# Linear attention with a mixture of experts: the first phase's routing mask from the fourth value and index, ranks kept as 16-bit tables

## The edit

The mask is no longer the sum of four one-hots: an expert is in it if its biased logit is above the fourth largest, or equal to it and its index is not above the fourth index. That is one compare of the index row with the fourth index for all chunks (`upto`), then for each chunk two two-step instructions of 64 columns (`level`, `mask`). The column sum `mgrp` follows at once. The first phase no longer picks the ranks: ACT copies the whole rank table of the group (128 x 256) as 16-bit integers into `rank_a` or `rank_b`. In `route_first` the table is added to the experts' bases, and the one-hots made there pick base and rank together; `route_second` then only converts. TensorE waits for ACT's copy of a group's table ahead of the next rank matmuls.

```diff
--- before.py
+++ after.py
@@ -7,6 +7,7 @@
 F32R = mybir.dt.float32r
 BF16 = mybir.dt.bfloat16
 I32 = mybir.dt.int32
+I16 = mybir.dt.int16
 U32 = mybir.dt.uint32
 ALU = mybir.AluOpType
 ACT = mybir.ActivationFunctionType
@@ -36,7 +37,7 @@
 assert 2 * F == P
 SHARED_COLS = (slice(0, 2 * KD * 512), slice(2 * KD * 512, SW))
 GU = ((4, 5), (0, 1))
-LINKS = 9
+LINKS = 8
 WC = KD * 4 * P
 TAB = 2 * P + 2
 SLOTS = NSTEP + 3
@@ -98,7 +99,6 @@
             prod = sb("prod", [P, CH * TOPK, E])
             oh = sb("oh", [P, CH * TOPK, E], BF16)
             idxf = sb("idxf", [P, NT * TOPK])
-            rank = sb("rank", [P, NT * TOPK])
             posf = sb("posf", [P, CH * TOPK])
             iota_e = sb("iota_e", [P, E])
             base2 = sb("base2", [P, E])
@@ -106,13 +106,17 @@
             ps4 = sb("ps4", [P, NT])
             pi4 = sb("pi4", [P, NT])
             ecl = sb("ecl", [P, 2])
+            slot_of = sb("slot_of", [P, CH, E])
+            rank_a = sb("rank_a", [P, NT // 2, E], I16)
         we = [keep(f"we{i}", [P, 2, WE]) for i in range(2)]
         wd = [keep(f"wd{i}", [P, D]) for i in range(2)]
         sg = keep("sg", [P, 2 * P])
         hT = keep("hT", [P, P])
         ys = [keep(f"ys{i}", [P, 2, D]) for i in range(2)]
         with ExitStack() as st:
-            lc = sb_in(st)("lc", [P, NT, E])
+            sb = sb_in(st)
+            lc = sb("lc", [P, NT, E])
+            rank_b = sb("rank_b", [P, NT // 2, E], I16)
         with ExitStack() as st:
             sb = sb_in(st)
             xz = sb("xz", [P, BLK, 2 * KD, TB])
@@ -145,6 +149,8 @@
             i8 = sb("i8", [P, CH, 8], U32)
             mx = sb("mx", [P, CH])
             mask = sb("mask", [P, CH, E], BF16)
+            upto = sb("upto", [P, CH, E])
+            level = sb("level", [P, CH, E])
             mgrp = sb("mgrp", [P, E])
             macc = sb("macc", [P, E], BF16)
             tot_a = sb("tot_a", [P, E], I32)
@@ -228,6 +234,7 @@
         wgt_ready = sem("wgt_ready")
         mask_ready = sem("mask_ready")
         rank_mm = sem("rank_mm")
+        rank_kept = sem("rank_kept")
         macc_ready = sem("macc_ready")
         tot_mm = sem("tot_mm")
         etab_mm = sem("etab_mm")
@@ -316,6 +323,10 @@
 
         xz_back = xz_dram.rearrange("s (a i) b m -> s b i a m", i=TB)
 
+        def rank_rows(g):
+            half = NSB // 2
+            return (rank_a, rank_b)[g // half][:, (g % half) * CH:(g % half + 1) * CH, :]
+
         def tok(b):
             return slice(b * SB, (b + 1) * SB)
 
@@ -587,6 +598,8 @@
                 high(2)
                 gate(3)
                 high(3)
+                act.wait_ge(rank_mm, g + 1)
+                act.copy(rank_rows(g), bank[3][:, 0:CH * E].rearrange("p (c e) -> p c e", c=CH)).then_inc(rank_kept, 1)
                 if more:
                     rows_T(g + 1)
 
@@ -789,26 +802,28 @@
                 if more:
                     statistics(g + 1, q + (u + 1) // RING, (u + 1) % RING)
                 shared(1)
-                link(dve.tensor_tensor(oh[:], iota_e[:].unsqueeze(1).to_broadcast([P, CH * TOPK, E]),
-                                       idx.unsqueeze(2).to_broadcast([P, CH * TOPK, E]), ALU.is_equal))
+                last = idx.rearrange("p (c k) -> p c k", c=CH)[:, :, TOPK - 1:TOPK]
+                link(dve.tensor_tensor(upto[:], per_chunk(iota_e[:]), last.to_broadcast([P, CH, E]), ALU.is_le))
+                dve.nop(nofuse=True)
+                for c in range(CH):
+                    ins = dve.scalar_tensor_tensor(level[:, c, :], lgb[:, c, :], m8[:, c, TOPK - 1:TOPK], upto[:, c, :],
+                                                   ALU.is_ge, ALU.mult)
+                    link(ins) if c == CH - 1 else None
+                dve.nop(nofuse=True)
+                for c in range(CH):
+                    ins = dve.scalar_tensor_tensor(mask[:, c, :], lgb[:, c, :], m8[:, c, TOPK - 1:TOPK], level[:, c, :],
+                                                   ALU.is_gt, ALU.max)
+                ins.then_inc(mask_ready, 1)
+                dve.wait_ge(mask_ready, g + 1)
+                link(dve.tensor_reduce(mgrp[:], mask[:].rearrange("p c e -> p e c"), AX.X, ALU.add))
                 shared_low(0)
                 shared_low(1)
                 shared(2)
-                dve.nop(nofuse=True)
-                with nc.allow_low_precision(reason="counts below 256 are exact"):
-                    dve.tensor_reduce(mask[:], oh[:].rearrange("p (c k) e -> p c e k", k=TOPK), AX.X, ALU.add).then_inc(mask_ready, 1)
                 shared_low(2)
                 shared(3)
                 shared_low(3)
 
                 dve.wait_ge(rank_mm, g + 1)
-                rk = bank[3][:, 0:CH * E].rearrange("p (c e) -> p c e", c=CH)
-                oh4 = oh[:].rearrange("p (c k) e -> p c k e", k=TOPK)
-                prod4 = prod[:].rearrange("p (c k) e -> p c k e", k=TOPK)
-                link(dve.tensor_tensor(prod4, oh4, rk.unsqueeze(2).to_broadcast([P, CH, TOPK, E]), ALU.mult))
-                dve.nop(nofuse=True)
-                link(dve.tensor_reduce(rank[:, bass.ds(g * CH * TOPK, CH * TOPK)], prod[:], AX.X, ALU.add))
-                link(dve.tensor_reduce(mgrp[:], mask[:].rearrange("p c e -> p e c"), AX.X, ALU.add))
                 dve.tensor_tensor(macc[:], macc[:], mgrp[:], ALU.add).then_inc(macc_ready, 1)
                 assert n[0] == LINKS, n
                 if more:
@@ -877,15 +892,17 @@
                 idx = idxf[:, q * CH * TOPK:(q + 1) * CH * TOPK]
                 n = side(dve.tensor_tensor(oh[:], iota_e[:].unsqueeze(1).to_broadcast([P, CH * TOPK, E]),
                                            idx.unsqueeze(2).to_broadcast([P, CH * TOPK, E]), ALU.is_equal))
+                if q == 0:
+                    dve.wait_ge(rank_kept, NSB)
+                n = side(dve.tensor_tensor(slot_of[:], rank_rows(q), per_chunk(base2[:]), ALU.add))
                 dve.wait_ge(side_step, n)
-                choose(base2[:].unsqueeze(1).unsqueeze(1).to_broadcast([P, CH, TOPK, E]))
+                choose(slot_of[:].unsqueeze(2).to_broadcast([P, CH, TOPK, E]))
 
             def route_second(q):
                 dve.wait_ge(side_step, routing_ops[0])
                 n = side(dve.tensor_reduce(posf[:], prod[:], AX.X, ALU.add))
                 dve.wait_ge(side_step, n)
-                dve.tensor_tensor(pos[:, q * CH:(q + 1) * CH, :].rearrange("p t k -> p (t k)"), posf[:],
-                                  rank[:, q * CH * TOPK:(q + 1) * CH * TOPK], ALU.add).then_inc(pos_ready, 1)
+                dve.tensor_copy(pos[:, q * CH:(q + 1) * CH, :].rearrange("p t k -> p (t k)"), posf[:]).then_inc(pos_ready, 1)
                 choose(lc[:, q * CH:(q + 1) * CH, :].unsqueeze(2).to_broadcast([P, CH, TOPK, E]))
 
             def route_third(q):
@@ -1103,6 +1120,7 @@
 
                 pe.wait_ge(mask_ready, g + 1)
                 pe.wait_ge(macc_ready, g + 1)
+                pe.wait_ge(rank_kept, g)
                 for c in range(CH):
                     o = bank[3][:, c * E:(c + 1) * E]
                     pe.matmul(o, upper[:], mask[:, c, :], start=True, stop=False)
@@ -1240,6 +1258,7 @@
 
             def total_counts():
                 pe.wait_ge(macc_ready, NSB + 1)
+                pe.wait_ge(rank_kept, NSB)
                 pe.matmul(bank[3][:, CH * E:CH * E + E], ones_bf[:], macc[:], start=True, stop=True).then_inc(tot_mm, 1)
 
             def expert_table():
```

## The computation

```python
xn = layernorm(x)
x + lightning_attn(xn) + moe(xn)      # 16 heads of 128, decayed linear attention, gated, RMS-normed

def moe(xn):                          # E = 64 experts, F = 64, top 4 of 64; two shared experts of 256
    logits = flat @ router_w                              # flat: [4096, 256]
    scores = softmax(logits)
    _, topk_idx = top_k(logits + router_bias, 4)
    topk_scores = take_along_axis(scores, topk_idx)
    topk_scores = topk_scores / topk_scores.sum(-1)
    comb = zeros(n, E).at[:, topk_idx].set(topk_scores)
    routed = einsum("ne,nef,efd->nd", comb, silu(flat @ wg) * (flat @ wu), wd)
    shared = (silu(flat @ swg) * (flat @ swu)) @ swd
    return routed + shared
```

## Where the time went without the edit

| | |
|---|---|
| time, median of 3 | 1886.6 us (1884.63 to 1887.48) |
| the profiled execution's own time | 1880.75 us |
| its span | 1878.0 us |
| TensorE matmul busy | 1782.8 us (95%) |
| VectorE busy | 1227.3 us (65%) |
| ACT busy | 706.9 us (38%) |
| GpSimd busy | 580.0 us (31%) |
| the chain that ended last | PE 86%, DVE 5%, unknown queue 4%, issue 3%, ACT 1% |

### One profiled run, no edit

How to read it: one execution, slowest core, us unless ns; L and a number is a source line. 1 busy time by engine, 2 the same in 40 slices (tenths; PEclk the granted TensorE clock), 3 DMA queues, 4 the chain that set the end, 5 groups by cost and what they waited for, 6 DMA issues and landing times.

```text
span 1878.0 us, 34315 instructions
## 1 busy us (share of the span) xinstructions
PE 1782.8 (95%) x12213; PEld 1583.0 (84%) x12213; DVE 1227.3 (65%) x2463; ACT 706.9 (38%) x1331; POOL 580.0 (31%) x794
## 2 busy tenths in 40 slices
PE   6999888888879999999999999999999999999998
PEld 5887777777768888888888888888999999999997
DVE  7888565655646565665666656657777777776566
ACT  4333222323334444444444444443334333334332
POOL 2331333333334333333333333323323223210001
PEclk9999998898989999999999999999999999999999
DMA  6566321121225767667676676742222222120013
GB/s 219 209 224 220 115 76 57 57 74 57 73 64 184 222 198 220 201 205 214 206 218 206 199 219 201 220 143 82 77 71 68 74 63 85 51 79 1 1 49 109
DMA packets 194873, 249.37 MB, mean 133 GB/s; under 512 B 27281, under 2 KB 161937, under 8 KB 194705
## 3 DMA queue, kind: packets, MB, share of 16 engines
q1 hardware_dynamic: 150032, 138.09, 24.8%
q0 software_dynamic: 32256, 83.93, 13.7%
q10 hardware_dynamic: 12416, 25.17, 3.6%
HBM read 135.92 MB, written 111.17 MB: 132 GB/s over the span
## 4 chain that ended last, share of the span: by engine, by line
PE 86%; DVE 5%; another core or an unknown queue 4%; issue 3%; ACT 1%; DMA 0%; POOL 0%; DVEq 0%; ACTq 0%; POOLq 0%
PE bank L1166 7%; PE bank L1146 6%; PE bank L1167 6%; PE bank L1168 6%; PE bank L1207 6%; PE bank L1148 6%; PE bank L1147 6%; PE bank L1190 6%; PE bank L1210 6%; PE bank L1198 5%; PE bank L1230 5%; PE bank L1238 3%; PE bank L1219 3%; PE bank L1221 3%; PE bank L1220 3%
## 5 line engine op out<-in xcount | busy, mean ns | idle before, releaser
L520 POOL DMA_DIRECT2D xsT<-rows_turned x384 | 209.1, 551 | 333.3 <-PE bank L1230 195.5
L1166 PE MATMUL bank<-wh,xh 128*128 128x256 f32 x1024 | 311.0, 304 | 0.0
L614 ACT ACTIVATE kv<-bank 128x512 f32<-128x512 f32 x256 | 152.8, 597 | 405.4 <-PE bank L1168 315.0
L1168 PE MATMUL bank<-wh,xl 128*128 128x256 f32 x1024 | 288.5, 282 | 0.0
L1167 PE MATMUL bank<-wl,xh 128*128 128x256 f32 x1024 | 288.2, 281 | 0.0
L958 DVE SCALAR_TENSOR_TENSOR state<-state,hc,bank 128x128 f32<-128x128 f32 x448 | 155.8, 348 | 99.2 <-PE bank L1198 52.1
L1210 PE MATMUL bank<-qp,state 128*128 128x128 f32 x960 | 192.3, 283 | 23.7 <-DVE state L958 19.8
L529 POOL DMA_INDIRECT yk<-slot_y,pos x128 | 127.5, 996 | 282.5 <-DVE xr L930 234.0
L1146 PE MATMUL bank<-xh,wh 128*128 128x512 f32 x512 | 210.2, 411 | 1.8 <-issue 1.8
L1207 PE MATMUL bank<-sm,kv 128*128 128x128 f32 x1024 | 198.6, 282 | 10.9 <-DVE sm L944 9.9
L1148 PE MATMUL bank<-xh,wl 128*128 128x512 f32 x512 | 204.4, 399 | 4.1 <-issue 4.1
(11 more groups left out here) (162 smaller groups left out, 3650.4 us busy)
## 6 DMA issues: line engine op xcount, KB each, us to landing
slot_x<-zeros ACTq DMA_DIRECT2D x8, 3072.0 KB, 9.9
we<-wexp_in SPq DMA_DIRECT2D x192, 128.0 KB, 2.4
xs<-slot_x SPq DMA_DIRECT2D x96, 256.0 KB, 3.7
rows_turned<-xz POOLq DMA_DIRECT2D x96, 256.0 KB, 2.8
xsT<-rows_turned POOLq DMA_DIRECT2D x384, 64.0 KB, 2.7
slot_y<-ys SPq DMA_DIRECT2D x96, 256.0 KB, 2.8
wd<-wdown_in SPq DMA_DIRECT2D x192, 64.0 KB, 2.5
raw<-wqkv_in SPq DMA_DIRECT2D x16, 384.0 KB
```

Source lines behind the costliest of these rows:

```text
L520: pool.dma_start(xsT[q % 2][b * TB:(b + 1) * TB, :, :, :].rearrange("p a k j -> p a (k j)"), xz_back[q % 2, b]).then_inc(xsT_loaded[q % 2] ...
L614: act.activation(kv[i % 2][:, 2 * half:2 * half + 2, :].rearrange("p c n -> p (c n)"), bank[half][:], ACT.Silu).then_inc((k_silu, v_silu)[ ...
L1166: pe.matmul(dst, lh, rh, start=(k == 0), stop=False)
L1168: mm = pe.matmul(dst, ll, rh, start=False, stop=(k == KD - 1))
```

## Measured

New time over old: 1.0081, so slower.

The changed kernel takes 1899.6 us (1894.5 to 1903.7) against 1884.4 us of the kernel before in the same sessions: ratio 1.0081, 95% interval 1.0068 to 1.0093, slower by about 15 us, which is 0.8%. The forecast was 1889.0 us, no change that counts, with 1880 to 1895 us as its range.

A forecast was written before the change was run, and what follows sets the result against it. TensorE was taken to bound the first phase, with VectorE's stretch to the third low part deciding its waits. 1886.6 + 1.5 (down-matmul waits) + 0.9 (table sums in the slots) = 1889.0 us; range 1880 to 1895 us.

The forecast's parts named there:

- its price of TensorE's wait: First phase, down matmuls: TensorE waits for the third low part 0.15 to 0.2 us later, +1.5 us over eight groups.
- the stretch on VectorE: First phase, second gated product to third low part: what counts for TensorE, 5.20 us before and 5.35 after.
- The 8.1 us ahead of the rank matmuls: TensorE's wait for VectorE's mask, all eight groups: goes away, but TensorE then waits at the down matmuls instead.
- The wait for ACT's rounding: Ahead of the third low part: the mask reduction no longer hides ACT's rounding of the third product, 0.69 us.
- the small instructions: VectorE's new mask block: twice four small instructions at 0.61 us each four, priced by the four MAX8.
- two low parts and a product: VectorE, behind the new mask block: two low parts and the third gated product take 2.1 us.
- The forecast's own way to slower: Small two-operand instructions cost twice a MAX8, some 0.6 us a group, slots pay in full: about 1895 us; slower 0.33.
- The sum: The forecast's addition over first phase and routing slots: 1886.6 + 1.5 + 0.9 = 1889.0 us, no change that counts.
- ACT's copy: First phase: ACT's copy of the ranks falls into its idle time; no cost counted.
- The table sum: Eight routing slots: 256 columns, 0.41 us each, at most +3.3 us, mostly covered, counted as +0.9.
- VectorE's work at the end of the group: Product and reduction after the rank matmuls leave VectorE; nobody waits for VectorE there, so no gain counted.

## Review

### Why the prediction was wrong

The main cause of the measured outcome is TensorE's clock. The change makes TensorE idle for about 2 us in one piece in each group of the first phase (17.3 us in eight), and 0.4 to 1.3 us after it starts again the granted clock falls to 0.5 (1.2 GHz instead of 2.4) for some 3.4 us. Down matmuls and transposes that took 3.00 us took 4.56 us. Over eight groups that is about 12 us of the 16.4 us by which the phase ends later. With the idle time filled with useless matmuls, and VectorE's work unchanged, the clock stayed at full speed, the phase ended 12.2 us earlier, and the kernel took 1883.7 us instead of 1899.6. The forecast added 2.4 us to the time of the kernel before; 15.2 us were measured. The step that failed is its price of TensorE's wait: the length of the wait alone, with nothing for the clock behind it.

- That TensorE bounds the phase, and that what counts is the stretch on VectorE from the second gated product to the third low part (`shl` of `ft` 2, which the down matmuls need), was right. In the changed kernel TensorE's waits, 17.3 us, end with that low part (another 0.4 us do not). The 8.1 us ahead of the rank matmuls went away as foreseen and were not won. The wait for ACT's rounding ahead of that low part, no longer hidden, was foreseen too: 0.69 us in the forecast, 0.68 us measured.
- The size of that stretch was off. The forecast had 5.35 us after 5.20 before; it is 5.79. The term that failed is the small instructions: four two-operand instructions of 64 columns were put at 0.61 us, by four MAX8 of 64 columns, and took 1.02 and 0.87 us (mean 305 and 288 ns for one). Together that is 0.67 us more; two low parts and a product that took 1.89 us instead of 2.1 gave 0.2 back. TensorE starts its down matmuls 0.45 us later for it, not 0.15 to 0.2. That is about 4 us of the whole (eight times 0.45 is 3.6; with the idle time filled and the clock at full speed the phase ended 4.2 us later than before), not 1.5. The forecast's own way to slower put the small instructions at twice a MAX8 and came to 1895 us. They took 1.4 to 1.7 times a MAX8, less than that, and the measured time was beyond it all the same.
- The trace of the kernel before had nearer rows for these instructions. Instructions of the same kind, with two tensors and a scalar per partition, stand in it with 128 columns, one operand in a bank (mean 348 ns), and with 256 columns (483 ns). A straight line through the two gives an estimate of 280 ns for 64 columns, against 214 ns for a MAX8.

```profile
L958 DVE SCALAR_TENSOR_TENSOR state<-state,hc,bank 128x128 f32<-128x128 f32 x448 | 155.8, 348 | 99.2 <-PE bank L1198 52.1
```

- The Trainium skill, page "VectorE: DVE Perf Modes", section "The TRN2 errata — SBUF-src ops pay a fixed extra latency per instruction", says that many small tiles pay a fixed cost each. The trace agrees in kind: four instructions of 64 columns take 0.87 to 1.02 us, one of another kind with 256 columns takes 0.41 to 0.42.
- The step that failed worst was that a wait on TensorE costs its own length. The sum moved the idle time from the rank matmuls to the down matmuls and priced only the difference. It left the clock out altogether, at four fifths of the loss in a group (1.56 of 2.01 us).
- The Trainium skill, page "TensorE: Matmul & The Clock Gate", section "Part 1: The HAM clock gate (the "warmup" mystery)", says that a monitor in hardware sets whether half of the clock's pulses are passed or all of them, "based on how busy the PE has been recently". The traces agree with the two levels (granted clock 1.00 or 0.50 within a group) and with idleness as the cause, since filling the idle time brought the clock back.
- How long TensorE idles ahead of the down matmuls decides, but no single length parts the outcomes. In the profiled executions the clock stayed at 1.00 with 0.99 + 0.39 us (the kernel before) and with one piece of 1.10 to 1.68 us (the change with the column sum moved behind the last low part, 1882.4 us, 0.14% faster than before). One piece of 1.91 to 2.89 us (the change) lost it in all eight groups. Between them both came out. With the rank matmuls held back so that two pieces stand there (1897.6 us), 0.91 + 0.92 us lost the clock once and left it three times, 1.29 + 0.81 us left it, and 0.94 + 0.81 us lost it. In the kernel before with the column sum early (ratio 1.004), 0.99 + 0.87 us lost it three times and left it three times. Whether one piece is worse than two of the same sum is not shown, as no run had one piece of 1.8 us. A small change of VectorE's order, 0.63 us, so decides over 17 us.
- The rest of the sum hardly counted. ACT's copy (0.37 us a group) hides, as foreseen. The table sum takes 0.42 us in each of eight slots and is covered; the forecast had counted 0.9 us for it. The rank tables alone took 1884.8 us against 1885.3. VectorE's work at the end of the group, 2.4 us a group, was worth nothing, as foreseen.
- Open: with the idle time filled the median is 5.8 us better than the longer phase allows. About 4 us of that is a higher granted clock (a mean of 0.979 over the execution, in the median, against 0.977 for the kernel before, which comes to 3.8 us of a span of 1884); what raised it, and in which stage, was not found.

### What to carry to other kernels

When a change moves or lengthens a wait of TensorE, look at how much idle time gathers between two busy stretches, not only at its sum over the kernel; here up to 1.7 us cost their length, and about 2 us cost 1.6 us more, because the matmuls behind them ran at half clock. Put nothing that can wait ahead of the instruction that TensorE needs next: the column sum was due much later, and its 0.63 us, put early, cost 17 us. Price small VectorE instructions by the nearest row with the same operands (two tensors and a scalar per partition), not by the nearest in size.

### What the runs showed of the hardware

- The granted clock falls after TensorE has started again, not in the idle time (0.4 to 1.3 us after, in the eight groups of the changed kernel). In the fourth group it was 1.00 from 103 to 106 us, 0.90 in the next microsecond, then 0.50 until about 110.2 us, while TensorE was busy without a break.
- The same idle time has two outcomes in one execution: 0.91 + 0.92 us in one kernel and 0.99 + 0.87 us in another each lowered the clock in some groups and left it in others.
- With 24 bf16 matmuls, 1.50 us in all, put into the idle time, 0.58 to 1.10 us of it was left in a group and the granted clock stayed at 1.00 from 20 to 186 us.
- Four instructions with two tensors and a scalar per partition, 64 columns each, take 0.87 to 1.02 us on VectorE, where four MAX8 of 64 columns take 0.61.
